# Where VectorE empties the K tiles among its additions for the next chunk's statistics, in the K and V stage of an eight-core attention and feed-forward kernel

### Which function is being tuned?

```python
def reference(x, Wq, bq, Wk, bk, Wv, bv, Wo, bo, W, b, A, B, gate_w, gate_b):
    # attention on _layernorm(x); x is (2, 4096, 4096), 32 query heads, 4 K/V heads of 128
    Q = x @ Wq.T + bq        # 4096 wide
    K = x @ Wk.T + bk        # 512 wide
    V = x @ Wv.T + bv        # 512 wide
    attn = softmax(Q K^T / sqrt(128)); out = (attn V) @ Wo.T + bo
    # ...
    x = x + _layernorm(attention(_layernorm(x)))
    x = x + _layernorm(ffn(_layernorm(x)))   # 4096 x 4096 product plus a low-rank part with a gate
    return x
```

### What was edited?

In chunks c = 2 to 7 of the loop, the four evictions of K of chunk c - 1 stand behind the additions of pairs 1, 4, 7 and 10 (counted from 0), where they stood behind pairs 7, 9, 11 and 13. The evictions of chunk 0 and of chunk 7 stay where they are. Nothing is added and nothing is removed.

```diff
@@ kv_vector @@
     for c in range(1, NC):
         for p in range(16):
             add(c, p)
-            if c >= 2 and p in (7, 9, 11, 13):
-                empty(c - 1, (p - 7) // 2)
+            if c >= 2 and p in (1, 4, 7, 10):
+                empty(c - 1, p // 3)
         chain(c)
```

### Where does the old version spend its time?

One profiled execution on the slowest core, in us unless ns is written; L12 is line 12 of the kernel. 1 busy time (PEld: TensorE's weight loads), 2 busy tenths in 40 slices (PEclk: granted clock), 3 DMA queues, 4 the chain that ended last, 5 costly groups with the idle time before them and its releaser, 6 DMA issues.

```text
span 3421.9 us, 51995 instructions; the slowest of 8 cores (3413.5 to 3421.9 us)
## 1 busy us (share of the span) xinstructions
PE 3030.5 (89%) x19786; PEld 1564.4 (46%) x19786; DVE 864.1 (25%) x1410; ACT 1440.5 (42%) x1415; POOL 454.0 (13%) x863
## 2 busy tenths in 40 slices
PE   6789988599999899999999999999999759999970
PEld 2334433244444566666666666644444344444430
DVE  4777576711100000000000000002121391111133
ACT  2233221022111799999999999930000060000013
POOL 1000000122222000000000000012223202222210
PEclk9899999899999999999999999999999958999985
DMA  9534530255555100000000000025555566666659
GB/s 152 96 50 64 83 51 0 30 71 71 72 74 73 19 2 1 1 2 1 2 2 1 2 2 2 2 38 81 78 80 78 89 183 106 116 110 112 116 114 329
DMA packets 158078, 218.55 MB, mean 64 GB/s; under 512 B 17808, under 2 KB 116752, under 8 KB 157840
## 3 DMA queue, kind: packets, MB, share of 16 engines
q0 software_dynamic: 123072, 143.74, 30.2%
q1 hardware_dynamic: 34768, 71.48, 6.4%
HBM read 325.29 MB, written 33.55 MB: 105 GB/s over the span
## 4 chain that ended last, share of the span: by engine, by line
PE 73%; DVE 10%; ACT 5%; issue 5%; DMA 4%; SPq 1%; DVEq 0%; ACTq 0%; POOL 0%; POOLq 0%
PE psmaster L456 25%; PE psmaster L393 12%; PE psmaster L364 9%; PE psmaster L342 6%; PE psmaster L344 6%; PE psmaster L366 6%; PE psmaster L470 4%; PE psmaster L472 3%; ACT probs L851 3%; DMA WKV<-wkv_l 2%; ACT xsq L903 2%; DVE psmaster L778 1%; DVE acc_q L720 1%; DVE XA L780 1%; DMA ubuf<-usc 1%
## 5 line engine op out<-in xcount | busy, mean ns | idle before, releaser
L851 ACT ACTIVATE probs<-psmaster,negc 128x1024 bf16<-128x1024 f32 x1024 | 1084.2, 1111 | 38.9 <-PE psmaster L366 34.8
L393 PEld LDWEIGHTS psmaster<-Vaug,probs 128*128 128x128 bf16 x8192 | 543.7, 97 | 261.3 <-issue 25.5
L393 PE MATMUL psmaster<-Vaug,probs 128*128 128x129 bf16 x8192 | 631.4, 220 | 18.6 <-DVE att_tm L586 18.1
L456 PE MATMUL psmaster<-wring,XN 128*128 128x512 bf16 x2048 | 454.4, 381 | 7.8 <-DVE yA L686 3.8
L456 PE MATMUL psmaster<-wring,QA 128*128 128x512 bf16 x2048 | 449.2, 381 | 8.5 <-DVE yA L686 3.9
L364 PE MATMUL psmaster<-QA,K 128*128 128x512 bf16 x1024 | 387.1, 378 | 41.4 <-issue 7.1
L342 PE MATMUL psmaster<-XA,wqbf 128*128 128x512 bf16 x1024 | 393.6, 384 | 34.1 <-DVE XA L780 34.1
L344 PE MATMUL psmaster<-XA,wqbf 128*128 128x512 bf16 x1024 | 392.9, 384 | 0.0
L366 PE MATMUL psmaster<-QA,K 128*128 128x512 bf16 x1024 | 387.5, 378 | 0.0
L974 POOL DMA_DIRECT2D wring<-wo_t x256 | 135.1, 529 | 1457.2 <-PE psmaster L456 1434.3
L456 PEld LDWEIGHTS psmaster<-wring,QA 128*128 128x128 bf16 x2048 | 198.8, 98 | 258.6 <-issue 25.0
(11 more groups left out here) (137 smaller groups left out, 2030.2 us busy)
## 6 DMA issues: line engine op xcount, KB each, us to landing
XA<-x_c POOLq DMA_DIRECT2D x64, 512.0 KB, 12.6
wqbf<-wq_l POOLq DMA_DIRECT2D x256, 128.0 KB, 3.0
wring<-wo_t POOLq DMA_DIRECT2D x256, 128.0 KB, 3.1
wring<-wf_t POOLq DMA_DIRECT2D x256, 128.0 KB, 3.1
xbuf<-x_tm SPq DMA_DIRECT2D x64, 256.0 KB, 3.0
ubuf<-usc SPq DMA_DIRECT2D x32, 512.0 KB, 14.7
WKV<-wkv_l POOLq DMA_DIRECT2D x16, 512.0 KB, 18.2
usc<-yA SPq DMA_DIRECT2D x32, 256.0 KB, 2.6
```

The lines of the kernel that those rows point to most:

```text
L393: last = pe.matmul(ps[:, 4 + j // 3, at:at + 129], s["probs"][:, n % NPR, j * 128:(j + 1) * 128], s["Vaug"][:, h % KVH, kc, 0:129], start= ...
L456: mm = pe.matmul(ps[:, tb, :], left(kb, tb), s["wring"][0:rows, g % WSLOTS, :], start=(kb == 0), stop=(kb == per - 1), skip_group_check=True)
L851: sc.activation(s["probs"][:, n % NPR, :], flat(ps[:, sb:sb + 2, :]), AF.Exp, bias=s["negc"][:, h:h + 1], scale=SCALE).then_inc(S("a_exp"), 1)
```

### What were the times without the change?

| | before |
|---|---|
| median of 3 executions | 3427.34 us (3426.23 to 3431.57) |
| profiled execution, its own time | 3423.45 us |
| span in the profile, slowest core (core 5) | 3421.9 us |
| spans of the eight cores | 3413.5 to 3421.9 us |
| granted TensorE clock, mean of each core | 0.947 to 0.949 of full speed |
| PE (TensorE matmul) busy | 3030.5 us, 89% |
| DVE (VectorE) busy | 864.1 us, 25% |
| ACT (ScalarE) busy | 1440.5 us, 42% |

### Did it help?

Faster: a run takes 1.5% less time than it did.

The changed kernel takes 0.9851 of the time of the kernel before, with a 95% interval of 0.983 to 0.9872. On the 3429.44 us that the kernel before took on the same chip this is about 3378 us, some 51 us less (44 to 58 by the interval). The plain median of the four executions, 3408.83 us, says less: in two of them the cores of one die had a lower granted clock, and the ratio leaves those out.

What follows compares the result with a forecast made beforehand. TensorE was taken to bound the K and V stage, held by banks VectorE had not emptied; about 42 us from chunks 1 to 5 plus 8 from chunk 6, about 50 off 3427.3, gave 3377 us, 8 times in 10 between 3368 and 3395.

Steps and rivals of the forecast that it cites:

- in chunks 1 to 5 the wait goes, at 6.23 us and 2.2 us of slow tile each, 42 us in all: K and V stage, chunks 1 to 5: TensorE's bank wait and slow tile vanish, 5 x (6.23 + 2.22), about 42 us.
- all four evictions keep their lead, as they come 8 us apart and the tiles 7.1: K evictions on VectorE: first done eight us before its bank is wanted, later ones about 8 us apart against 7.1 pitch.
- about half of chunk 6's 16.5 us comes back, at V tile 4: Chunk 6: 13.95 us wait, 2.6 slow tile; chunk 7's tile 1 waits about 5 for V tile 4's bank, leaving 8.
- some 1.5 us of VectorE's room remain: VectorE ahead of the statistics: 11.90 us idle shrinks by 8 us less TensorE time per chunk; some 1.5 us remain.
- the nearest rival: K and V stage: additions become the bound, TensorE waits at statistics instead; 3428 us or just above; within 0.2%: 0.03, slower: 0.01.

### Why was the prediction right, and which of its terms were off?

The forecast was 3377 us, faster, with a range of 3368 to 3395. The measured ratio of 0.9851 (0.983 to 0.9872) makes about 3378 us.

**Main cause.** TensorE was held in each of chunks 1 to 6 by VectorE's order of work. A tile needs a PSUM bank (the place its sums are kept) that VectorE has emptied, and the K tile in that bank had been finished long before: in chunk 3 it was finished at 300.33 us and emptied from 319.98 on, behind eight pairs of additions. With the evictions behind pairs 1, 4, 7 and 10, the six waits of chunks 1 to 6 went from 46 us to 0.5 us, with 4.6 us of new waits behind them, and the tiles that had run slow behind them took 7.07 us again in chunks 1 to 5. (All of TensorE's V tiles waited 53.5 us in ten waits for K before and 7.9 us in five after; the rest, in chunks 0 and 7, stayed.) The stretch from the statistics of chunk 1 to those of chunk 7 went from 415.69 to 362.44 us on one core: 53.25 us, against about 51 in the whole. With the evictions of chunk 6 alone put back, that stretch took 8.1 to 8.5 us more and a wait of 13.93 us was there again.

The Trainium skill, PSUM — Partial Sum Buffer, section "Engine vs sequencer instructions", says that the queues of ScalarE and VectorE are strictly first in, first out. The traces agree: the ready eviction ran only at its own place among the additions, at 319.98 us in the kernel before, and 4 us after the additions began with the change. The Trainium skill, Perfetto Trace Analysis, section "Optimization Strategy", says that a gap that repeats on the engine that should be saturated can mean too little SBUF or PSUM for the next tile. Here the gap of 6.2 to 6.6 us in each of five chunks was such a wait for a bank, and it went away with the same number of banks, because they were given back sooner.

**The step "in chunks 1 to 5 the wait goes, at 6.23 us and 2.2 us of slow tile each, 42 us in all".** The mechanism held: from chunk 2 to chunk 6 the changed kernel's statistics follow each other at 58.73 us with no wait. The size was low: 44.9 us between the statistics of chunks 1 and 6 on the core it was worked out on, 9.0 a chunk and not 8.45. The one chunk that it was scaled from was on the small side. On that core the five chunks gave 9.9, 7.7, 8.6, 9.2 and 9.4 us, as the waits were 6.2 to 6.6 us and the tile behind them took 8.4 to 9.9 us in place of 7.07.

**The step "all four evictions keep their lead, as they come 8 us apart and the tiles 7.1".** It held: in the changed kernel the second eviction started 7.8 us after the first, and no tile of chunks 1 to 5 waited. It mattered that all four moved. With the first eviction alone moved, V tile 6 did not wait but V tile 7 waited 4.43 us for the second eviction, and only 15.4 of 55.9 us were gained on the core compared. A reading of the trace before by its one wait alone would have missed this, since the second wait was hidden behind the first. How far ahead an eviction is brings nothing: with the four behind pairs 4, 7, 9 and 12 the stage took within about 2 us of the same, ratio 0.9869 (0.9833 to 0.9906).

**The step "about half of chunk 6's 16.5 us comes back, at V tile 4".** It held. TensorE waited 4.01 us there, where 5 was forecast, and the tile after it took 9.79 us on one core and 8.47 on another; waits of 0.46 and 0.64 us for K came besides, which the forecast did not name. Chunk 6 gave 8.4 us (9.8 on the other), where 8 was forecast.

**The step "some 1.5 us of VectorE's room remain".** It was 1.0 to 1.3 us. The forecast does not state how it came to 1.5: 8.4 us off 11.90 leave 3.5, and only with the 1.9 us of the statistics matmuls taken off is it about 1.5. This was the nearest rival: had the room been gone, TensorE would have waited at the statistics in place of the bank. With each eviction done twice, 3.2 us more of VectorE in a chunk, that happened: five waits of 2.1 us on average ahead of the statistics, and 16 to 17 us more in the stage, about 11 of them up to chunk 6 and 5 behind it. So in chunks 1 to 5 of the changed kernel TensorE sets the pace, with VectorE only about 1 us behind.

**Afterwards.** On the core compared nothing was given back: its Q stage began 53.9 us earlier and its scores 53.7 us. Over the eight cores the scores began 50.5 us earlier on average, which is near the 51 us of the whole. The core that was slowest in the profiled execution gained less than the stage for two reasons. Its statistics of chunk 1 came at 150.49 us, where they came at 144.89 before, so that of 55.9 us gained in the stage 50.3 were left at the scores and 49.9 at its last matmul. And the part behind its last matmul took 114.7 us where it took 104.8, so that its span was 40.0 us shorter. This last part took 101.4 to 108.0 us over the cores before and 103.4 to 114.7 after; why it varies is open.

The low terms (42 for 44.9, 8 for 8.4) and what the cores lost outside the stage nearly cancel, so the closeness of 3377 to 3378 is partly luck; the interval is 14 us wide.

### What carries over to other kernels?

When an engine that works in program order both feeds one consumer and frees buffers for another, write down for each buffer when it is ready and when it is wanted, in the schedule as it would be without the wait, and place its release between the two. Do so for all of them: moving only the release that the profile names moves the wait to the next one, here from 6.2 us to 4.4. Then look at the consumer that is now served later; here the additions kept about 1.2 us.

### What did the runs show that was not expected?

Four things with their numbers. The same wait does not always cost the same slow tile: 6.2 to 6.6 us of standing still were followed by tiles of 8.3 to 10.0 us in place of 7.07, and the wait of 13.9 us by tiles of 8.4 to 9.9. After 2.08 us, the tile took 7.07 us in one core and 8.75 in another, and after the waits of 1.4 us or less always 7.07. The granted clock of a whole stretch (147 to 490 us on one core) shows the slow tiles: 0.94 with the waits and 1.00 without. What decides how slow a tile gets was not found.

A lower granted clock can hide a wait. On one core with only the first eviction moved, the granted clock was 0.81 from 350 to 480 us, tiles took 8.58 us, and the wait of 4.43 us for VectorE was not there, though the chunk took 71.4 us where a core at 0.97 took about 65.

Work that an engine does twice can cost more than the room lets one expect: 3.2 us of VectorE in each of six chunks, with about 1.2 us of room in five of them, made 16 to 17 us and not the 13 that the sum gives.

The first chunk starts at different times from run to run: the statistics of chunk 1 stood between 144.6 and 150.5 us over all cores, and so the whole time is a poor measure of a few microseconds in one stage. The time between two fixed points of the stage agreed within 1.7 us across the cores that kept their clock in each of the five changed kernels, and within 3.2 us in the kernel before.
